# Interleaved first tiles, W masked by chunk, group products inside the F loop, and another order of VectorE's work

## The edit

The diff does the following.

- TensorE: the F loop of the first six tiles waits for W chunk by chunk. The products of groups 0 and 1 move from before and inside that loop to after chunk 8 and after Y of tile 6. Group 2 is asked for after the first chunk of F(10) and no longer after chunk 16 of F(9); group 3 after the first chunk of F(13), no longer chunk 8; later groups after chunk 16 of F(4g), no longer chunk 24.
- VectorE: the first F evacuations go ahead of the second half of group 1; the statistics of tiles 8 to 11 are woven with the evacuations of tiles 6 and 7 in another order; in steady work, a group's first tile is evacuated together with its second.
- ScalarE: another order of squares, terms and gelus; GpSimd: W masked in pieces of 512, x tiles 6 and 7 loaded after the first masks, tiles 8 to 13 loaded ahead of the bias adds, terms of the first tiles interleaved. The first x tile is loaded in two halves.

```diff
--- before.py
+++ after.py
@@ -86,6 +86,7 @@
         w2_ld = [sem(f"w2_ld{i}") for i in range(8)]
         w1_ld = [sem(f"w1_ld{i}") for i in range(8)]
         sm_ld = [sem(f"sm_ld{i}") for i in range(6)]
+        x_half = sem("x_half")
         x_ld = [sem(f"x_ld{i}") for i in range(XS)]
         W_ld = [sem(f"W_ld{i}") for i in range(3)]
         fm_ld = [sem(f"fm_ld{i}") for i in range(3)]
@@ -191,7 +192,7 @@
 
         def group_at(i, c):
             for g in range(2, NGR):
-                if (i, c) == ((9, 16) if g == 2 else (13, 8) if g == 3 else (4 * g, 24)):
+                if (i, c) == ((10, 0) if g == 2 else (13, 0) if g == 3 else (4 * g, 16)):
                     return g
             return None
 
@@ -219,8 +220,13 @@
                 bank_free(y_unit(i))
                 if i == EARLY:
                     t.wait_ge(sumw_ev, 1)
-                t.wait_ge(x_ld[i % XS], x_count(i))
+                if i == 0:
+                    t.wait_ge(x_half, 16)
+                else:
+                    t.wait_ge(x_ld[i % XS], x_count(i))
                 for c in range(SC):
+                    if i == 0 and c == SC // 2:
+                        t.wait_ge(x_ld[0], 16)
                     if i == 0 and c >= 28:
                         t.wait_ge(a_ev, c + 1)
                     m = t.matmul(unit_bank(y_unit(i))[:, :], xc(i, c),
@@ -295,10 +301,8 @@
                      start=True, stop=True).then_inc(small_mm, 1)
             for i in range(2, EARLY):
                 y_product(i)
-            group_product(0)
             for c in range(SC):
-                if c % 4 == 0:
-                    t.wait_ge(w_mask, c // 4 + 1)
+                t.wait_ge(w_mask, c + 1)
                 w_sum(c)
                 for i in range(EARLY):
                     if c == 0:
@@ -307,10 +311,12 @@
                                  WmT32[:, c, :], start=(c == 0), stop=(c == SC - 1))
                     if c == SC - 1:
                         m.then_inc(unit_mm, 1)
-                if c == 24:
-                    group_product(1)
+                if c == 8:
+                    group_product(0)
             for i in range(EARLY, RC):
                 y_product(i)
+                if i == EARLY:
+                    group_product(1)
                 f_product(i)
 
 
@@ -343,6 +349,8 @@
 
             def x_sums(j):
                 v.wait_ge(x_ld[j % XS], x_count(j))
+                if j == 0:
+                    v.wait_ge(x_half, 16)
                 sums(xt(j), S[:, (j % 4) * 128:(j % 4 + 1) * 128], x_sum)
 
             def statistics(j):
@@ -379,7 +387,7 @@
                 v.tensor_tensor(R38[:, :, 2, :], Rr8, R38[:, :, 1, :],
                                 ALU.subtract).then_inc(r3_set, 1)
 
-            def group_second(g):
+            def group_moments(g):
 
                 if g == 0:
                     v.wait_ge(c_ld[1], 16)
@@ -403,6 +411,9 @@
                 after()
                 v.tensor_tensor(st(g, VAR), st(g, EX2E), st(g, MSQ),
                                 ALU.subtract).then_inc(var_set, 1)
+
+            def group_scales(g):
+
                 v.wait_ge(sd_set, g + 1)
                 step(v.reciprocal(st(g, RSTD), st(g, SD)))
                 after()
@@ -437,35 +448,47 @@
             group_first(0)
             statistics(4)
             statistics(5)
-            group_second(0)
+            group_moments(0)
+            group_scales(0)
             statistics(6)
             statistics(7)
             group_first(1)
-            group_second(1)
-            for i in range(EARLY):
+            for i in range(4):
                 f_evacuate(i)
+            group_moments(1)
+            group_scales(1)
+            f_evacuate(4)
+            f_evacuate(5)
+            statistics(8)
+            statistics(9)
             y_evacuate(6)
-            statistics(8)
+            statistics(10)
             f_evacuate(6)
             y_evacuate(7)
-            statistics(9)
+            statistics(11)
             f_evacuate(7)
-            statistics(10)
-            statistics(11)
             group_first(2)
             for i in range(8, RC):
                 j = i + 4
                 if i % 4 == 0:
+
                     if j < RC:
                         squares_sum(j)
-                    group_second(i // 4)
+                    group_moments(i // 4)
                     if j < RC:
                         x_sums(j)
+                    group_scales(i // 4)
+                elif i % 4 == 1:
+                    if j < RC:
+                        squares_sum(j)
+                    y_evacuate(i - 1)
                     y_evacuate(i)
+                    if j < RC:
+                        x_sums(j)
+                    f_evacuate(i - 1)
+                    f_evacuate(i)
                 else:
                     y_evacuate(i)
-                    if i % 4 == 1:
-                        f_evacuate(i - 1)
                     if j < RC:
                         statistics(j)
                         if j % 4 == 3:
@@ -477,6 +500,7 @@
             def square(j):
                 s.wait_ge(x_ld[j % XS], x_count(j))
                 if j == 0:
+                    s.wait_ge(x_half, 16)
                     s.wait_ge(a_mm, 32)
                 else:
                     s.wait_ge(xsq_read, j)
@@ -491,6 +515,10 @@
                 s.activation(st(g, SD), st(g, VAR), AF.Sqrt).then_inc(sd_set, 1)
 
             def prepare(i):
+                prepare_y(i)
+                prepare_w(i)
+
+            def prepare_y(i):
 
                 s.wait_ge(st_set, i // 4 + 1)
                 if i == 0:
@@ -507,10 +535,9 @@
                     s.wait_ge(u_op, i - 1)
                 s.activation(two(tb, i), b2B[:, :], AF.Identity,
                              scale=sti(i, SD)).then_inc(prep_b, 1)
-                if i >= EARLY:
-                    prepare_w(i)
 
             def prepare_w(i):
+
                 if i == 0:
                     s.wait_ge(sumw_ev, 1)
                 if i >= 2:
@@ -545,49 +572,52 @@
             raw(3)
             square(4)
             raw(4)
+            raw(5)
             square(5)
-            raw(5)
+            root(0)
+            prepare_y(0)
+            prepare_y(1)
             square(6)
-            root(0)
-            prepare(0)
-            prepare(1)
             square(7)
+            column_sums_w()
             root(1)
-            column_sums_w()
+            gelu(0)
             prepare_w(0)
+            prepare_y(2)
+            gelu(1)
             prepare_w(1)
-            gelu(0)
-            gelu(1)
-            prepare(2)
-            prepare(3)
+            square(8)
+            prepare_y(3)
+            gelu(2)
             prepare_w(2)
+            prepare_y(4)
+            gelu(3)
             prepare_w(3)
-            gelu(2)
-            gelu(3)
-            prepare(4)
-            prepare(5)
-            square(8)
+            square(9)
+            prepare_y(5)
+            prepare_y(6)
+            gelu(4)
             prepare_w(4)
+            gelu(5)
             prepare_w(5)
-            gelu(4)
-            gelu(5)
-            prepare(6)
+            square(10)
+            prepare_y(7)
+            prepare_w(6)
             gelu(6)
-            square(9)
-            prepare(7)
+            square(11)
+            prepare_w(7)
             gelu(7)
-            square(10)
-            square(11)
             square(12)
             for i in range(8, RC):
                 if i % 4 == 0:
+                    if i + 5 < RC:
+                        square(i + 5)
                     root(i // 4)
                     prepare(i)
-                    if i + 5 < RC:
-                        square(i + 5)
-                    gelu(i)
                     prepare(i + 1)
                 else:
+                    if i % 4 == 1:
+                        gelu(i - 1)
                     gelu(i)
                     if i % 4 < 3:
                         prepare(i + 1)
@@ -624,13 +654,17 @@
                 elif j >= 2:
                     released(52 + 2 * j)
                     released(53 + 2 * j)
-                g_.dma_start(out=xt(j), in_=x_in[j, :, :]).then_inc(x_ld[j % XS], 16)
+                if j == 0:
+                    g_.dma_start(out=xt(0)[:, 0:2048], in_=x_in[0, :, 0:2048]).then_inc(x_half, 16)
+                    g_.dma_start(out=xt(0)[:, 2048:D], in_=x_in[0, :, 2048:D]).then_inc(x_ld[0], 16)
+                else:
+                    g_.dma_start(out=xt(j), in_=x_in[j, :, :]).then_inc(x_ld[j % XS], 16)
 
             def w_load(q):
                 if q < 3:
                     g_.wait_ge(a_ev, 32)
                 else:
-                    g_.wait_ge(w_mask, q - 2)
+                    g_.wait_ge(w_mask, 4 * (q - 2))
                 g_.dma_start(out=fms[:, (q % 3) * 2048:(q % 3 + 1) * 2048],
                              in_=fm_in[:, q * 2048:(q + 1) * 2048]
                              ).then_inc(fm_ld[q % 3], 16)
```

(38 more changed lines are left out.)

## The computation

```python
def reference(x, w1, w2, b2, sparse_mask, W, mask):   # x (2, 4096, 4096), weights 4096 x 4096
    xn = (x - mean(x)) / sqrt(var(x) + 1e-5)          # over the last axis
    attn = einsum('ds,td->st', w1, w2) * sparse_mask
    y = gelu(einsum('bds,st->bdt', xn, attn) + b2)    # exact gelu
    f = einsum('bsh,oh->bso', xn, W * mask)
    return x + y + f
```

## Baseline

| | before |
|---|---|
| median of 3 runs | 1223.31 us (1221.89 to 1223.39) |
| profiled execution, its own time | 1223.58 us |
| its span on the slowest core | 1222.0 us |
| TensorE busy in the span | 1129.3 us (92%) |
| VectorE busy | 760.7 us (62%) |
| ScalarE busy | 442.7 us (36%) |
| GpSimd busy | 361.7 us (30%) |
| TensorE waiting for w1, while A is built | 25.9 + 6.7 us |
| TensorE waiting for the first x tile | 2.2 us |

### One profiled run, no edit

How to read it: one execution, slowest core, us unless ns; L and a number is a source line. 1 busy time by engine, 2 the same in 40 slices (tenths; PEclk the granted TensorE clock), 3 DMA queues, 4 the chain that set the end, 5 groups by cost and what they waited for, 6 DMA issues and landing times.

```text
span 1222.0 us, 14265 instructions; the slowest of 8 cores (1218.6 to 1222.0 us)
## 1 busy us (share of the span) xinstructions
PE 1129.3 (92%) x5067; PEld 569.6 (47%) x5170; DVE 760.7 (62%) x540; ACT 442.7 (36%) x374; POOL 361.7 (30%) x363
## 2 busy tenths in 40 slices
PE   4779999999699909998999999999999999999998
PEld 1324444445355404554555555555555555555554
DVE  0002222129981577888979797877869797887840
ACT  0000000015324425374544536364554536364531
POOL 2101111120586403151432314041422314151422
PEclk9889999999899959998999999999999999999999
DMA  8999999999854963755738374563728374654100
GB/s 133 183 180 199 186 186 189 181 180 169 204 140 64 178 154 69 156 101 106 147 69 173 72 161 79 129 113 94 147 61 172 70 164 77 139 106 101 43 18 27
DMA packets 45430, 156.47 MB, mean 128 GB/s; under 512 B 5296, under 2 KB 5296, under 8 KB 37168
## 3 DMA queue, kind: packets, MB, share of 16 engines
q0 software_dynamic: 22032, 113.29, 54.4%
q1 hardware_dynamic: 23328, 42.26, 10.7%
HBM read 245.74 MB, written 16.78 MB: 215 GB/s over the span
## 4 chain that ended last, share of the span: by engine, by line
PE 65%; DMA 14%; DVE 12%; issue 4%; POOL 3%; ACT 2%; DVEq 0%; POOLq 0%; ACTq 0%; SPq 0%
PE ps L233 27%; PE ps L226 27%; PE ps L280 10%; DVE S L337 9%; DMA w1r<-w_in 8%; DMA out_t<-aux 3%; DMA xi<-x_in 2%; DMA aux<-xres_in 1%; ACT w1r L483 1%; POOL aux L668 1%; PE ps L306 1%; DVE Tq L363 1%; DVE R L365 1%; POOL yb L655 1%; PE ps L265 0%
## 5 line engine op out<-in xcount | busy, mean ns | idle before, releaser
L337 DVE TENSOR_REDUCE S<-w1r 128x128 f32<-128x4096 f32 x80 | 351.2, 4409 | 2.2 <-ACT w1r L483 2.2
L226 PE MATMUL ps<-Ab,w2T 128*128 128x512 bf16 x1005 | 225.1, 379 | 1.2
L233 PE MATMUL ps<-WmT,w2T 128*128 128x512 bf16 x938 | 210.5, 379 | 0.9
L280 PE MATMUL ps<-w2T,w1r 128*128 128x512 bf16 x815 | 182.0, 381 | 8.2 <-DMA w1r<-w_in 6.7
L226 PEld LDWEIGHTS ps<-Ab,w2T 128*128 128x128 bf16 x1024 | 115.9, 113 | 105.1
L323 DVE TENSOR_TENSOR Ab<-ps,aux 128x512 bf16<-128x512 f32 x32 | 20.1, 684 | 224.8 <-PE ps L280 219.5
L655 POOL TENSOR_TENSOR yb<-yb,tb 128x512 f32<-128x512 f32 x64 | 81.2, 1269 | 262.8 <-ACT tb L508 261.6
L233 PEld LDWEIGHTS ps<-WmT,w2T 128*128 128x128 bf16 x960 | 108.2, 113 | 97.9
L668 POOL TENSOR_TENSOR aux<-aux,yb 128x512 f32<-128x512 f32 x64 | 81.4, 1271 | 238.1 <-ACT yb L526 230.3
L483 ACT ACTIVATE w1r<-w2T 128x4096 f32<-128x4096 bf16 x32 | 115.9, 3623 | 75.0 <-DVE S L337 75.0
L337 DVE TENSOR_REDUCE S<-w2T 128x128 f32<-128x4096 bf16 x32 | 141.2, 4411 | 0.0
(11 more groups left out here) (62 smaller groups left out, 945.7 us busy)
## 6 DMA issues: line engine op xcount, KB each, us to landing
w1r<-w_in POOLq DMA_DIRECT2D x64, 512.0 KB, 23.5
w2T<-x_in POOLq DMA_DIRECT2D x32, 1024.0 KB, 10.8
xi<-x_in POOLq DMA_DIRECT2D x16, 1024.0 KB, 12.0
w1r<-x_in POOLq DMA_DIRECT2D x16, 1024.0 KB, 10.6
aux<-xres_in SPq DMA_DIRECT2D x64, 256.0 KB, 4.0
out_t<-aux SPq DMA_DIRECT2D x64, 256.0 KB, 6.8
aux<-sm_in SPq DMA_DIRECT2D x32, 256.0 KB, 15.7
w2T<-w_in POOLq DMA_DIRECT2D x8, 512.0 KB, 33.1
```

Of the source, the lines that this page charges most:

```text
L226: m = t.matmul(unit_bank(y_unit(i))[:, :], xc(i, c), Ab32[:, c, :], start=(c == 0), stop=(c == SC - 1))
L233: m = t.matmul(unit_bank(f_unit(i))[:, :], xc(i, c), WmT32[:, c, :], start=(c == 0), stop=(c == SC - 1))
L280: i = t.matmul(ps[(b % 2) * 4 + j][:, :], w1s[:, n % 8, dd, j * 128:(j + 1) * 128], w2T32[:, d, :], start=(d == 0), stop=(d == SC - 1))
L337: v.tensor_reduce(dst, src.rearrange("p (h k l) -> p k h l", h=8, l=4), AX.XY, ALU.add).then_inc(read, 1)
```

## On the chip

The kernel now needs 3.6% less time.

| | before | changed |
|---|---|---|
| median | 1223.35 us | 1178.63 us |
| span of the profiled execution, slowest core | 1222.0 us | 1177.4 us |
| TensorE busy in the span | 1129.3 us (92%) | 1130.2 us (96%) |
| VectorE busy | 760.7 us (62%) | 761.7 us (65%) |
| mean granted TensorE clock, slowest core | 0.972 | 0.991 |

The ratio of the changed kernel to the one before is 0.9636, 95% interval 0.9617 to 0.9655: 44.7 us faster, and within a microsecond of the 1178 us that were predicted.

A forecast was written before the change was run, and what follows sets the result against it. TensorE was taken to bound the kernel. Gains of 30, 3, 9.2, 2 and 5 us were summed to 49 us, against 4 us of new waits: 1223.3 - 49 + 4 = 1178 us, range 1166 to 1198.

The forecast's parts named there:

- About 30 of the 33.7 us: TensorE's wait for the sums of tiles 8 to 11: new VectorE order and earlier x loads return about 30 us.
- Asked for half a unit later: TensorE's product for the group of tiles 8 to 11: its new place asks for the sums half a unit later.
- The 9.2 us should vanish: TensorE's wait for the first masked W: all 9.2 us go, as two x tiles ahead in the queue load later.
- The half load returns up to 2 us: Load of the first x tile, now in two halves: up to 2 us gained.
- 5 us of slow matmuls: TensorE matmuls running slow after each long wait: 2.5 us extra, twice, 5 us in all to be gained.
- 4 us of new waits: TensorE: new, smaller waits for banks or for the next group, 4 us lost.
- The other group waits: TensorE's waits for group sums besides the 33.7 us one: most of them, 3 us, to be gained.
- The strongest way to a slower kernel: Residual transfers of tiles 6 and 7 delay VectorE as before; product waits 30 us, bank wait adds 10 us: about 1230 us.
- what still gates these evacuations: VectorE's evacuations of tiles 6 and 7: still gated by the store and residual chain, counted against the gain.

## Review

### Why the prediction was right

**The main cause.** In the kernel before, TensorE stood still for 33.7 us because the row sums of tiles 8 to 11 (group 2) came late, and they came late because VectorE had been given evacuations ahead of them. It idled 32.4 us in front of Y of tile 6, whose term GpSimd added only after its work on the first six tiles, and then had 35 us of reductions (eight of 4.4 us) to do with TensorE's product behind them. The last four of the eight stood behind F of tile 7 as well, which a late residual transfer held up:

```profile
436.76 0.75 DVE L425 SCALAR_TENSOR_TENSOR aux<-ps,stt,aux 128x512 f32<-128x512 f32 x1 [7.22 <-POOL aux L668]
437.43 17.39 DVE L337 TENSOR_REDUCE S<-w1r 128x128 f32<-128x4096 f32 x4
```

The change places two tiles' statistics in the long idle time and none behind F of tile 7. Both halves are needed: whatever is done earlier, with four reductions (17.4 us) behind an evacuation at 436.8 us the sums would not be ready before 458.7 us (an estimate: 436.8 and 0.7 for the evacuation, 17.3 for the reductions, 3.9 for the group's end). With that order alone put into the kernel before it took 1204.1 us (one execution) and not 1223.3 us; with it alone taken out of the changed kernel the time rose from 1178.6 to 1197.9 us. Both ways it is worth 19 of the 44.7 us. The Trainium skill says in "PSUM — Partial Sum Buffer", section "Engine vs sequencer instructions", that VectorE's queue is strictly first in, first out; the trace agrees: with the old order and early loads VectorE sat idle 23.5 us while tile 8, loaded and squared by 381.4 us, lay ready until 399 us.

**"About 30 of the 33.7 us"** was to come back of the long wait, through the order and earlier x loads. The wait vanished entirely. The order is not all of it: in the changed kernel, loads of tiles 8 to 13 that were issued 17 us later cost 10.8 us, and the places at which TensorE asks for the groups' sums, put back, cost 5.4 us. With the four parts taken out one at a time (order, loads, places, and x tiles 6 and 7 behind W) the losses add up to 41.3 of 44.7 us (19.3 + 10.8 + 5.4 + 5.8); as the parts act on the same waits, the sum need not close.

**"Asked for half a unit later".** So the prediction put the new place of group 2's product (a unit is 32 matmuls, 6.9 us). This step was wrong. From chunk 16 of F(9) to the first chunk of F(10) lie half of F(9) and all of Y(10), one and a half units; the trace shows TensorE asking 10.4 us later. It did no harm to the sum, as the wait was counted as a whole. And the place has no value by itself: in the kernel before, with the places alone changed, the time stayed at 1222.5 us (median of three), since group 3 then waited 8.9 us. It pays only where VectorE's chain from group to group is short enough to keep up.

**What made that chain short enough** was not in the prediction. From the sums of group 2 to those of group 3, and on to group 4, VectorE took 52.0 and 53.4 us in the kernel before, and the same in it with the order alone or the places alone; the changed kernel took 46.1 and 47.3 us. What is missing is in VectorE's waits: 5.5 us of idle time ahead of the Y of every group's second tile, for which GpSimd's term was late, and 1.7 us for ScalarE's root, which the pairing of two tiles and the split of the group's second half fill with reductions. TensorE needs 41.4 us from the product of group 2 to that of group 3 (three tiles, 6.91 us a unit), 44.9 us from there to group 4, and 55.3 us between later groups; so VectorE falls short by 4.7 and 2.4 us at the first two and no wait is left after that. TensorE waited only 2.7 and 0.5 us there, as the sums of group 2 had been 1.2 us early and small delays of its own, a slow stretch of 1.7 us among them, held it up between the products. This was read from the traces; no run took the pairing out alone.

**"The 9.2 us should vanish"**, TensorE's wait for the first masked W, with two x tiles moved behind W in the transfer queue. The wait fell to 0.8 us (now for a bank), and the F loop started 8.4 us earlier. With the two x tiles loaded ahead of W again the wait was 7.7 us and the time 5.8 us longer. W queued behind x data was the cause. The masks in smaller pieces did little for this wait, by the trace: the first piece of W was there at 303.3 us, 9 us before TensorE came for it.

**"The half load returns up to 2 us"**, the first x tile loaded in two halves. It returned nothing, as far as the traces tell; no run took it out alone. TensorE did start Y of tile 0 at 265.3 us and not at 267.9 us, but then waited 2.4 us for tile 1, and the column sums behind both tiles were ready at 284.5 us in both kernels: tile 1 came no earlier than before.

**"5 us of slow matmuls" and "4 us of new waits".** The prediction expected two slow stretches of 2.5 us behind the long waits to go. Three are gone: 2.7 us at the start of the F loop, 2.2 us behind group 2's product (15 matmuls by the kernel, where the row on which the 2.5 us rested counts 14), and 2.4 us behind group 4's (the last 7 matmuls of F(16) took 3.0 us where 1.5 us is the rule, Y of tile 17 took 8.0 us and not 7.1 us). Two of 1.7 us each are new, behind the waits for groups 1 and 3: a net 3.9 us and not 5. The new waits are 1.7 us for group 1, 2.7 us for group 3 and 1.8 us for banks, 6 us and not 4. The other group waits of the kernel before, 5.0 us, fell to 0.5 us, where 3 us of them had been counted on. Some 5 us were counted too little (3.7 of the long wait, 1.5 of the others) and some 5 us too much (2 for the half load, 1.1 of slow matmuls, 2.2 of new waits); that they cancelled, and so the nearness of 1178 to 1178.6 us, is luck.

**The strongest way to a slower kernel did not come about.** It had VectorE waiting as long as before for the residual transfers of tiles 6 and 7, which also stood in the prediction as what still gates these evacuations. With x loads issued right after the F loop, the stores and residual loads between 378 and 440 us took a median of 4.2 and 3.1 us, where they had taken 12.3 and 10.1 us, and both F evacuations ran without a wait. The earlier x loads are what shortened them: in the changed kernel with only these loads 17 us later the medians were 15.2 and 12.3 us. Tile 8 was squared 10 us later there, so the 10.8 us that this run lost come from both, and no run parts them.

### What to carry to other kernels

When the bounding engine waits for a value from an in-order engine, look for that engine's own long idle time further up: what it waited for there may need nothing from the value, and work for the value can be placed ahead of it. Before moving the point at which a result is asked for, check who sets the time at which the next results are ready; if a chain elsewhere does, a wait that is shortened here comes back one group later. Put the data needed next ahead in a transfer queue, not the data that merely can be loaded already.

### What the hardware showed that was not expected

While GpSimd masked W, VectorE's operations of four elements per partition took microseconds. Timeline of the kernel before:

```profile
328.48 4.10 POOL L645 TENSOR_TENSOR WmT<-WmT,aux 128x2048 bf16<-128x2048 bf16 x1
...
329.36 3.25 DVE L398 TENSOR_SCALAR stt<-stt 128x4 f32<-128x4 f32 x1
332.53 0.16 DVE L399 TENSOR_SCALAR stt<-stt 128x4 f32<-128x4 f32 x1
```

and of the changed kernel, where the mask is four instructions of 1.2 us:

```profile
335.25 4.89 DVE L420 TENSOR_TENSOR stt<-stt 128x4 f32<-128x4 f32 x1
335.61 4.50 POOL L681 TENSOR_TENSOR WmT<-WmT,aux 128x512 bf16<-128x512 bf16 x4
```

Both ended with GpSimd's work (332.6 and 340.1 us), and the reductions beside the masks kept their 4.4 us. The Trainium skill describes this in "SBUF — State Buffer", section "Who interferes with whom": an exclusive lock on a port pair shared by VectorE and GpSimd, held for the whole instruction, which reductions never need. The trace agrees, with one thing more: four shorter instructions back to back held VectorE off as long as one long one, so the smaller pieces gave it no gap. VectorE's instruction had begun 0.4 us before the first of the four, while GpSimd was issuing a transfer, so these rows do not tell whether the first mask alone would have stopped it.

A short wait of TensorE can be followed by a slow stretch. After 1.7 us of waiting for group 1 the granted clock was 0.83 over the next 10 us (370 to 380 us), and 32 matmuls took 8.8 us where 7.1 us is the rule; in the changed kernel with VectorE's order put back a wait of 2.7 us at the same place was followed by a clock of 1.00 and 7.07 us. Across the 28 us of standing still in the kernel before (430 to 458 us) the granted clock was 0.50, the 1.2 GHz level. So a wait's length alone did not tell whether it would cost a slow stretch as well.
